# Factorization machine on one core: who issues V, how long TensorE warms up, how the last tile is cut, and who checks the first tile

### What is the reference?

```python
xf = x.astype(V.dtype)
xv = xf @ V
sum_sq = jnp.sum(xv * xv, axis=-1)
sq_sum = xf @ jnp.sum(V * V, axis=-1)
second_order = 0.5 * (sum_sq - sq_sum)
linear = g_bias + xf @ bias
return linear + second_order[:, None]
```

### Which lines change?

- V is issued by Sync alone, all four quarters of each third.
- The scalar's load moves from GpSimd's queue to Sync's, behind V; on GpSimd's queue only one quarter of tile 0 stands ahead of bias and odd chunk, the other three behind them.
- 10 products on a constant instead of 16.
- Tile 3 comes in pieces of 8, 2 and 2 words instead of 6, 4 and 2.
- ScalarE no longer checks tile 0. It checks tiles 1 and 2, the first 8 words of tile 3 and the last 2. VectorE checks tile 0 (OR of two halves, mask, maximum) behind the turning of tile 1 and the combination of tile 0, and in tile 3 the middle 2 words instead of 4.
- VectorE weighs the first third of V ahead of its work on the second.

```diff
-    PIECES = ... [(T - 1, 0, 6), (T - 1, 6, 10), (T - 1, 10, ND)]
+    PIECES = ... [(T - 1, 0, 8), (T - 1, 8, 10), (T - 1, 10, ND)]
-        cuts = [0, 1, 3] if (t, d0) == (T - 1, 0) else ...
+        cuts = [0, 1, 4] if (t, d0) == (T - 1, 0) else ...
-    CHECKS = [(t, 0, ND, [t]) for t in range(T - 1)] + [(T - 1, 0, 6, [T - 1]), (T - 1, 10, ND, [T + 1])]
+    CHECKS = [(t, 0, ND, [t]) for t in range(1, T - 1)] + [(T - 1, 0, 8, [T - 1]), (T - 1, 10, ND, [T + 1])]
-    WARM_UP = 16
+    WARM_UP = 10
@@ sync
-                load_v(sp, n, (0, 1))
+                load_v(sp, n, range(NQ))
+            sp.wait_ge(g_cleared, 1)
+            sp.dma_start(g_in[:, 0, F:E], g_bias.rearrange("(a b) -> a b", b=1)).then_inc(g_landed, 16)
@@ gpsimd
-            load_x(pool, 0, (0, 1))
+            load_x(pool, 0, (0,))
             pool.wait_ge(bias_cleared, 1)
             load_bias(pool)
             load_odd(pool)
-            pool.wait_ge(g_cleared, 1)
-            pool.dma_start(g_in[:, 0, F:E], ...).then_inc(g_landed, 16)
-            load_x(pool, 0, (2, 3))
+            load_x(pool, 0, (1, 2, 3))
@@ scalar
-            for n in range(NL):
-                load_v(act, n, (2, 3))
@@ vector
+            def check_tile(t):
+                words = x_words[:, t, :, :]
+                nc.vector.tensor_tensor(folded[:, :, :], words[:, :, 0:QW // 2], words[:, :, QW // 2:QW], ALU.bitwise_or
+                                        ).then_inc(tile_folded, 1)
+                dve.wait_ge(tile_folded, 1)
+                nc.vector.tensor_scalar(folded[:, :, :], folded[:, :, :], TOP_BITS, None, ALU.bitwise_and).then_inc(tile_folded, 1)
+                dve.wait_ge(tile_folded, 2)
+                nc.vector.tensor_reduce(seen_any[:, 0:1], folded[:, :, :].rearrange("p g w -> p (g w)"), AX.X, ALU.max
+                                        ).then_inc(seen_ready, 1)
-            keep_rest(2)
-            keep_rest(3)
-            sum_squares(2)
-            sum_squares(3)
@@ vector, after the turned bias
             weigh(0)
+            keep_rest(2)
+            keep_rest(3)
+            sum_squares(2)
+            sum_squares(3)
             weigh(1)
@@ vector, loop over tiles 0 to 2
                 if t:
                     combine(t - 1)
+                if t == 1:
+                    check_tile(0)
@@ vector, tile 3
-            nc.vector.tensor_tensor(groups, part_words(T - 1, 3, 4), part_words(T - 1, 4, 5), ALU.bitwise_or).then_inc(x_seen, 1)
-            nc.vector.tensor_scalar(seen[:, :], seen[:, :], TOP_BITS, None, ALU.bitwise_and).then_inc(masked, 1)
+            nc.vector.tensor_scalar(groups, part_words(T - 1, 4, 5), TOP_BITS, None, ALU.bitwise_and).then_inc(masked, 1)
@@ tensor
-            pe.wait_ge(seen_ready, 1)
-            nc.tensor.matmul(foreign_ps[0:1, 0:1], seen_any[:, :], ones[:, 0:1], start=True, stop=False)
+            pe.wait_ge(seen_ready, 2)
+            nc.tensor.matmul(foreign_ps[0:1, 0:1], seen_any[:, 0:1], ones[:, 0:1], start=True, stop=False)
+            nc.tensor.matmul(foreign_ps[0:1, 0:1], seen_any[:, 1:2], ones[:, 0:1], start=False, stop=False)
```

More of the change, by code:

```diff
@@ L50, in factorization_machine @@
     NS = ND // PAIR
-    PIECES = [(t, 0, ND) for t in range(T - 1)] + [(T - 1, 0, 6), (T - 1, 6, 10), (T - 1, 10, ND)]
+    PIECES = [(t, 0, ND) for t in range(T - 1)] + [(T - 1, 0, 8), (T - 1, 8, 10), (T - 1, 10, ND)]
     FIRST_PIECE = list(range(T))
@@ L55, in factorization_machine @@
     for k, (t, d0, d1) in enumerate(PIECES):
-        cuts = [0, 1, 3] if (t, d0) == (T - 1, 0) else list(range(d0 // PAIR, d1 // PAIR, 3)) + [d1 // PAIR]
+        cuts = [0, 1, 4] if (t, d0) == (T - 1, 0) else list(range(d0 // PAIR, d1 // PAIR, 3)) + [d1 // PAIR]
         for s, end in zip(cuts, cuts[1:]):
@@ L104, in factorization_machine @@
         seen = sb("seen", [P, GT * S * PAIR], u32)
-        seen_any = sb("seen_any", [P, 1], fp32)
+        seen_any = sb("seen_any", [P, 2], fp32)
+        folded = sb("folded", [P, GT, QW // 2], u32)
         minus_half = sb("minus_half", [P, 1], fp32)
@@ L146, in factorization_machine @@
         x_turned_ready = sem("x_turned_ready")
-        x_seen = sem("x_seen")
+        tile_folded = sem("tile_folded")
         masked = sem("masked")
@@ L254, in _ @@
             load_odd(pool)
-            pool.wait_ge(g_cleared, 1)
-            pool.dma_start(g_in[:, 0, F:E], g_bias.rearrange("(a b) -> a b", b=1)).then_inc(g_landed, 16)
-            load_x(pool, 0, (2, 3))
+            load_x(pool, 0, (1, 2, 3))
             place_low(0)
@@ L436, in _ @@
             groups = seen[:, :].rearrange("p (g c) -> p g c", g=GT)
-            nc.vector.tensor_tensor(groups, part_words(T - 1, 3, 4), part_words(T - 1, 4, 5), ALU.bitwise_or).then_inc(x_seen, 1)
-            dve.wait_ge(x_seen, 1)
-            nc.vector.tensor_scalar(seen[:, :], seen[:, :], TOP_BITS, None, ALU.bitwise_and).then_inc(masked, 1)
+            nc.vector.tensor_scalar(groups, part_words(T - 1, 4, 5), TOP_BITS, None, ALU.bitwise_and).then_inc(masked, 1)
             turn(first + 6)
@@ L442, in _ @@
             dve.wait_ge(masked, 1)
-            nc.vector.tensor_reduce(seen_any[:, :], seen[:, :], AX.X, ALU.max).then_inc(seen_ready, 1)
+            nc.vector.tensor_reduce(seen_any[:, 1:2], seen[:, :], AX.X, ALU.max).then_inc(seen_ready, 1)
             combine(T - 1)
```

### Where does the old version spend its time?

How to read it: one execution, slowest core, us unless ns; L and a number is a source line. 1 busy time by engine, 2 the same in 40 slices (tenths; PEclk the granted TensorE clock), 3 DMA queues, 4 the chain that set the end, 5 groups by cost and what they waited for, 6 DMA issues and landing times.

```text
span 43.7 us, 729 instructions
## 1 busy us (share of the span) xinstructions
PE 27.6 (63%) x250; PEld 26.8 (61%) x250; DVE 25.5 (58%) x70; ACT 33.4 (76%) x36; POOL 25.8 (59%) x48
## 2 busy tenths in 40 slices
PE   0000000000001999999999999999999999999910
PEld 0000000000001995999999999999999999999600
DVE  2300886009998989999925930050299285895330
ACT  0006999509980299959999999999899999999900
POOL 1899999999999999999905999500100020000000
PEclk9999999999999999999999999999999999999999
DMA  0489999999999999999999999999999999700000
GB/s 0 73 287 199 162 212 217 209 284 235 123 102 102 106 105 105 108 102 109 106 106 105 105 108 109 102 118 97 103 104 102 100 101 95 67 6 0 0 0 2
DMA packets 4884, 4.89 MB, mean 112 GB/s; under 512 B 1462, under 2 KB 4113, under 8 KB 4881
## 3 DMA queue, kind: packets, MB, share of 16 engines
q0 software_dynamic: 3776, 3.27, 79.8%
q1 hardware_dynamic: 624, 0.79, 6.3%
q10 hardware_dynamic: 480, 0.79, 4.9%
HBM read 14.48 MB, written 0.00 MB: 331 GB/s over the span
## 4 chain that ended last, share of the span: by engine, by line
PE 62%; DMA 16%; POOL 13%; issue 2%; DVE 2%; POOLq 0%
PE xv_ps L496 38%; DMA g_in<-in_L_rec_g_bias_dram 16%; PE gen_ps L485 15%; PE xv_ps L482 6%; POOL v_in L178 5%; POOL bias_in L185 3%; POOL x_all L194 3%; PE g_ps L480 1%; POOL bias_in L182 1%; POOL bias_in L181 1%; DVE xv L387 1%; PE xv_ps L500 1%; DVE xv_sq L392 1%; DVE general L447 0%; POOLq L535 0%
## 5 line engine op out<-in xcount | busy, mean ns | idle before, releaser
L307 ACT ACTIVATE v_sq<-x_all,minus_half 128x6272 bf16<-128x6272 fp8e4 (+2 forms) x5 | 20.7, 4135 | 0.4
L496 PE MATMUL xv_ps<-wall,x_all 128*128 128x195 bf16 x192 | 17.2, 248 | 0.0
L496 PEld LDWEIGHTS xv_ps<-wall,x_all 128*128 128x128 fp8e4 x192 | 16.7, 98 | 0.0
L194 POOL DMA_DIRECT2D x_all<-in_r_x_dram x24 | 13.1, 554 | 0.8 <-POOLq L535 0.8
L379 DVE STREAM_TRANSPOSE x_all<-x_all 128x384 uint32<-128x384 uint32 (+2 forms) x20 | 8.3, 468 | 4.6 <-DMA x_all<-in_r_x_dram 4.6
L480 PE MATMUL g_ps<-g_in,ones 1*128 1x1 f32 x2 | 0.6, 344 | 14.1 <-DMA g_in<-in_L_rec_g_bias_dram 14.1
L480 PEld LDWEIGHTS g_ps<-g_in,ones 1*128 1x128 f32 x2 | 0.5, 308 | 14.1 <-issue 14.1
L342 DVE TENSOR_TENSOR v_rest<-v_in 128x512 f32<-128x512 f32 (+1 forms) x6 | 4.8, 842 | 5.4 <-DMA v_in<-in_L_rec_V_dram 5.4
L485 PEld LDWEIGHTS gen_ps<-ones 128*128 128x128 f32 x32 | 6.5, 317 | 0.4 <-issue 0.4
L485 PE MATMUL gen_ps<-ones 128*128 128x128 f32 x32 | 6.7, 406 | 0.0
L244 POOL TENSOR_TENSOR wall<-v_rest 128x512 bf16<-128x512 f32 (+1 forms) x6 | 6.6, 1121 | 0.1
(11 more groups left out here) (36 smaller groups left out, 16.6 us busy)
## 6 DMA issues: line engine op xcount, KB each, us to landing
x_all<-in_r_x_dram POOLq DMA_DIRECT2D x12, 196.0 KB, 9.6
v_in<-in_L_rec_V_dram SPq DMA_DIRECT2D x6, 128.0 KB, 5.8
v_in<-in_L_rec_V_dram ACTq DMA_DIRECT2D x6, 128.0 KB, 6.8
x_all<-in_r_x_dram POOLq DMA_DIRECT2D x4, 100.0 KB, 12.6
x_all<-in_r_x_dram POOLq DMA_DIRECT2D x4, 64.0 KB, 11.5
x_all<-in_r_x_dram POOLq DMA_DIRECT2D x4, 32.0 KB, 11.2
v_in<-in_L_rec_V_dram POOLq DMA_DIRECT2D x4, 8.0 KB, 6.6
bias_in<-in_L_rec_bias_dram POOLq DMA_DIRECT2D x3, 7.0 KB, 7.8
```

The costliest lines, as they stand in the source:

```text
L194: queue.dma_start(x_words[S * i:S * i + S, t, :, lo // QUAD:hi // QUAD].bitcast(fp8), rows[:, :, START[i] + lo:START[i] + hi]).then_inc(x_ ...
L307: nc.scalar.activation(squares[:, :, lo:hi], x_words[:, t, :, lo // QUAD:hi // QUAD].bitcast(fp8), ACT.Square, bias=minus_half[:, 0:1], ac ...
L496: last = nc.tensor.matmul(xv_ps[t][:, :, :], rows[:, q, :], wall[:, QUAD * d + q, :, 0:E], start=False, stop=(u == LAST_TURN[T - 1] and d ...
```

### What were the times without the change?

| | before |
|---|---|
| median of 3 runs | 45.65 us (45.28 to 46.87) |
| profiled execution, its own time | 45.65 us |
| span of that profile | 43.7 us |
| TensorE busy | 27.6 us (63%) |
| ScalarE busy | 33.4 us (76%) |
| VectorE busy | 25.5 us (58%) |
| GpSimd busy | 25.8 us (59%) |
| GpSimd's DMA queue (x, bias, odd chunk, scalar) | 3776 packets, 3.27 MB, 79.8% of the 16 engines' span |
| Sync's and ScalarE's DMA queues (V) | 624 and 480 packets, 0.79 MB each, 6.3% and 4.9% |

### What was expected?

Limits: TensorE's waiting until 24.1 us, then the x transfer. From tile 2's landing 31.5 + 5.7 + 4.1 + 1.3 gave 42.6 us, flag near 43.0, end near 43.9 against 43.7; predicted time 45.8 us, range 44.6 to 47.2.

### Did it help?

The edit cost 4.3% of the run time.

| | before | changed |
|---|---|---|
| median | 45.45 us (45.27 to 46.87) | 47.87 us (46.98 to 49.19) |
| ratio, 95% interval | | 1.043 (1.038 to 1.048) |
| profiled execution, its own time | 45.65 us | 47.43 us |
| span of that profile | 43.7 us | 45.5 us |
| ScalarE busy | 33.4 us | 28.6 us |

What follows compares the result with a forecast made beforehand.

Steps and rivals of the forecast that it cites:

- the bytes to be moved stay the same, so I expect tiles 1 and 2 to land when they do now: x transfer: tiles 1 and 2 still land at 23.40 and 31.47 us, as the bytes to be moved are unchanged.
- The work on tile 0 could start near 18 to 20 us: Start: scalar some microseconds earlier and 10 products in about 4.2 us let tile 0 start then instead of 24.1 us.
- y was forecast near 41.3 us: TensorE's path from tile 2's landing: 0.5 us turning, twice 4.2 us products, combination; y gains at most 0.6 us.
- ScalarE's last checks: ScalarE from tile 2's landing: 31.5 + 5.7 + 4.1 + 1.3 gives 42.6 us, where it ends at 41.6 before.
- The tail behind the flag: Program end after the flag: about half of the 1.7 us seen after flag and store together before.
- the predicted end of 43.9 us: End of the program: the flag, near 43.0 us, sets it; 43.9 us against 43.7 before.
- The rival, the clock: TensorE idle about 28 to 32 us, lower clock up to doubles tile 2's 4.18 us: 47.7 us; slower over 2%: 0.28.
- VectorE's check of tile 0 fits in its wait for tile 2: VectorE: its new check of tile 0 fits in the time it waits for tile 2 to land.
- taking 4.8 us of work from ScalarE would gain nothing: ScalarE drops tile 0's check, but its check of tile 2 cannot start before the landing and already starts at 31.47 us.

### Why was the prediction wrong?

The prediction was 45.8 us, within 2% of before, with a range up to 47.2 us; measured was a median of 47.87 us against 45.45, a ratio of 1.043. The prediction gave slower by over 2% a chance of 0.28, with TensorE's clock as the strongest way there. Slower came mainly by another way, which it did not name.

**The main cause.** With Sync alone issuing V and only a quarter of tile 0 ahead of the small transfers, less is moved in the start, tile 2 lands 1.2 us later (32.64 against 31.47 us), and ScalarE's checks, which run without a pause from that landing to the end, take 0.86 us longer because the first piece of tile 3 has 8 words instead of 6. Together that is the 2.0 us by which the flag is late. With the pieces put back, and TensorE kept busy ahead of the tiles by 24 products on a constant, the span fell from 45.5 to 44.7 us; with V and the order of x put back as well, to 43.8, against 43.7 before (the device times of these two runs, 46.84 and 46.31 us in the profiled execution, lie further from their spans than before's 45.65 us, which stays unexplained).

**The step that failed: "the bytes to be moved stay the same, so I expect tiles 1 and 2 to land when they do now".** The bytes stayed, but not the rate. From 2.8 to 3.6 us the DMA engines moved 45 GB/s instead of 324, and 154 instead of 260 over 2 to 4 us. Tile 1 landed 1.65 us later and tile 2 1.17 us later. V by two queues alone brought 266 GB/s and 0.73 us of tile 2's landing back. V by one queue, done to the kernel before, made the landing 0.67 us later and cost 2.3% of the time (1.5 to 3.1%); there the time went by way of the late V itself, as ScalarE's checks started at 21.23 instead of 20.00 us. The order of tile 0 and the small transfers, put back alone, moved the landing by 0.27 us, which is no more than kernels with the same start differ by (32.39 to 32.64 us). With both undone, beside the old pieces and 24 products, all of it comes back (31.24 us). The landings give V by one queue the larger share; the times of the two runs, 1.036 and 1.031 of before, don't tell them apart. A DMA share of nine tenths of the whole span had been read as saturation, whatever the queues. But from 2 to 4 us the share was 0.92 where 154 GB/s were moved and 1.03 where 260 were, so busy engines don't say how much they move.

On this the measurement goes against a page: the Trainium skill, DMA: Bandwidth & Descriptors, Rules for kernel authors, says that spreading transfers over the issuing engines doesn't help bandwidth and saves only issue time. Here Sync had issued four loads of 128 KB by 2.57 us, 0.25 MB of them had been moved by 2.8 us, and in the 0.8 us that followed 0.01 MB more was moved, so the issue was not all that was waited for. With two queues each of them also came to a stop after about 0.26 MB, its first two loads, but at about 3.6 us and with 0.52 MB moved between them. Why a queue stops there, no run here shows.

**"The work on tile 0 could start near 18 to 20 us".** It started at 21.18. The scalar did come earlier (11.96 against 14.08 us) and the 10 products took 3.87 us, near the 4.2 expected, but VectorE was through with `wall` no earlier (20.6 against 20.1 us), as the first third of V came at 8.15 instead of 4.50 us. V by two queues alone did not mend that: V came at 4.83 us, but VectorE, which in the change weighs the first third of V ahead of its work on the second, then waited for the bias until 11.04 us, and tile 0 started at 21.25. What the start gained TensorE then waited away: 1.81 us ahead of tile 2.

**y was forecast near 41.3 us, ahead of before's 41.9, and was ready at 43.36.** Of this, 1.2 us is the landing. From the landing on the way took 10.7 us, not the 9.8 forecast; 0.5 us of that TensorE waited for the longer first piece of tile 3, a wait that the sum did not have. So the store moved back as well, to 43.39 from 41.90 us.

**ScalarE's last checks: right, but from the wrong landing.** The prediction had 11.1 us from the landing of tile 2 to their end; it was 43.59 - 32.64 = 10.95 us.

**The tail behind the flag was too short.** It was estimated at 0.9 us, half of the 1.7 us seen before; it took 1.5 us (44.02 to 45.5). With 1.2 us for the landing and 0.6 for this tail the predicted end of 43.9 us becomes 45.7, against 45.5 measured.

**The rival, the clock, was real, but slower did not need it.** The rival said that TensorE, idle ahead of tile 2, would do tile 2 at the lower clock and set the end. In the profile of the change the clock fell, but in tile 0 (5.93 us instead of 4.34, clock 0.50), where TensorE had time to lose, since x was late anyway. The 12 runs of the change go with the clock: two with a mean granted clock of 1.00 took 46.98 and 47.38 us, eight with 0.96 took 47.38 to 48.17 us, and two with 0.93 took 48.43 and 49.19 us. So the change was 1.5 to 1.9 us slower than the 45.45 us of before even where the clock did not fall, and runs in which it fell were mostly slower still, which would bring the median to 47.87; this is seen side by side and not tested, and in which tile the clock fell in the runs without a trace is not known. That full stretches of the rows have 0.50 or 1.00 agrees with the Trainium skill, TensorE: Matmul & The Clock Gate, Part 1, whose table has 1.2 GHz for the idle and 2.4 GHz for the busy state. Where it hit tile 2 it set the end: with the old pieces of tile 3 put back alone, ScalarE was done 1.1 us earlier and yet the time stayed at 1.047 of before, because after 3.24 idle us tile 2 took 5.94 us. 24 products ahead instead of 10 took that away (4.35 us, y at 42.5 instead of 44.0 us).

**Right:** VectorE's check of tile 0 fits in its wait for tile 2 (27.85 to 30.46 us, then 2.18 us of waiting). With the rest undone it cost no span (43.8 and 43.5 us against 43.5 to 43.8). It was also right that taking 4.8 us of work from ScalarE would gain nothing, as its check of tile 2, from which its last 10 to 11 us run, can't start before that tile lands; before, it had just finished tile 1 then (31.33 us).

### What carries over to other kernels?

A transfer that keeps the DMA engines busy on average can still lose its rate in the start; where a long stream ends last, compare the GB/s of the first microseconds, queue by queue, before moving loads from one queue to another. Work taken from an engine that waits for data gains nothing (here 4.8 us of it), while a longer last piece behind the last landing costs its full length (here 0.86 us). Cutting products that only keep TensorE busy is no gain where it then waits for data: the idle time can bring the lower clock into the tile that sets the end, as it did here after 3.24 us.

### What was unexpected of the hardware?

- With V on one queue little is moved from 2.8 to 3.6 us, 45 and 74 GB/s in the two kernels shown, though GpSimd's queue alone holds 74.9 and 74.4% of the engines' time; it is 324 and 312 GB/s in the two with V on two queues. These two come to the same stop from 3.6 to 4.4 us (122 and 118 GB/s). In all four each V queue had moved about 0.26 MB when it stopped, its first two loads.
- The granted clock of TensorE fell to 0.50 in the trace of the change after 2.06 us without products, with V by two queues alone and with the order alone put back after 2.18 us, and with the old pieces alone put back after 3.24 us, for some 1.6 us of extra time in the 48 products that followed (5.93 and 5.94 us against 4.34). It stayed at 1.00 after the 1.81 us that the change waited ahead of tile 2.
- The two kernels with 24 products on a constant took 2.1 to 2.8 us outside the span, where the kernel before took 1.8 to 1.9 and the others up to 2.0; what that is stays open.
